# A gated delta layer with experts: two solves on DVE, blanks through ACT's queue, the order of the weight loads, and a second buffer of decay rows

## What was changed

The solve of the first and of the last pair (`at_edge`) goes to DVE; the other six stay on POOL. The stores of blank rows are issued from ACT's queue, at the first 17 places that SCHEDULE has for them, instead of SP's. `late` is placed behind the last chunk's `au` and `su`, where it had been placed behind `ebload` of the last chunk but one. The decay rows `eb` get a second buffer and a semaphore for each, and are loaded two chunks ahead. All planned times are replaced, and the period PAIR goes from 94.99 to 93.38; within STEADY the first item of a pair moves from -62.3 to -48.4.

```diff
-PAIR = 94.99
+PAIR = 93.38
...
 GATES = [(("tap", 0, 2), [("gate", 1)]),
-         (("tap", 0, 3), [("gate", 2), ("gate", 3), ("tables", 0)] + [("dload", 0, c) for c in range(4)] + [("ebload", -1)]),
+         (("tap", 0, 3), [("gate", 2), ("gate", 3), ("tables", 0)] + [("dload", 0, c) for c in range(4)] + [("ebload", -2), ("ebload", -1)]),
...
-    out, step, before, ready = [], 0, {("oe", NC - 1), ("su", NC - 1), ("slot", NB - 3)}, {("base", NB - 3), ("ebload", NC - 2)}
+    out, step, before, ready = [], 0, {("oe", NC - 1), ("su", NC - 1), ("slot", NB - 3)}, {("base", NB - 3), ("au", NC - 1), ("su", NC - 1)}
...
+BLANKS = {item: t for t, item in enumerate([item for item in SCHEDULE if item[0] in ("blank", "blanks")][:NB + 1])}
...
+def at_edge(p):
+    return p in (0, NP - 1)
...
-        eb = hold(KR, C)
+        eb = (hold(KR, C), eb1)
...
# SP
-                if name == "ebload" and ix[0] + 1 < NC:
-                    n = ix[0] + 1
-                    wait(sp, S["kqs_out"], 2 * n)
+                if name == "ebload" and ix[0] + 2 < NC:
+                    n = ix[0] + 2
+                    wait(sp, S["kqs_out"], 2 * (n - 1))
                     for hp in range(2):
-                        sp.dma_start(eb[half(hp), :, :], tab[1, n * KR:(n + 1) * KR, half(hp)].unsqueeze(0).broadcast_to(
-                            [C, KR, C])).then_inc(S["eb_in"], 16)
+                        sp.dma_start(eb[n % 2][half(hp), :, :], tab[1, n * KR:(n + 1) * KR, half(hp)].unsqueeze(0).broadcast_to(
+                            [C, KR, C])).then_inc(s_eb[n % 2], 16)
...
-                if name == "blank" and ix[0] < 2:
-                    blank_ranks(ix[0])
-                if name == "blanks" and ix[0] + 2 <= NB:
-                    blank_ranks(ix[0] + 2)
...
# POOL
-                if name == "el":
+                if name == "el" and not at_edge(ix[0]):
...
-                    pool.wait_ge(S["eb_in"], 32 * (n + 1))
+                    pool.wait_ge(s_eb[n % 2], 32 * (n // 2 + 1))
...
# ACT
+                if (name, *ix) in BLANKS:
+                    t = BLANKS[name, *ix]
+                    act.wait_ge(S["blank_sent"], 16 * (t + 1))
+                    act.dma_start(by_rank[t * P:(t + 1) * P, :, :],
+                                  blank.unsqueeze(1).broadcast_to([P, E, WIDE])).then_inc(S["blank_sent"], 16)
...
# DVE
+                if name == "el" and at_edge(ix[0]):
+                    p, j = ix
+                    rows, cols = H - 1 - j, j + 1
+                    step = EL * p + 2 * j
+                    t = solve_tmp[:, 0:rows * cols].rearrange("p (i k) -> p i k", i=rows)
...
+                    v.tensor_tensor(t, nl[:, j + 1:H, j:j + 1].broadcast_to([P, rows, cols]),
+                                    tl[:, j:j + 1, 0:cols].broadcast_to([P, rows, cols]), ALU.mult).then_inc(S["el"], 1)
+                    dve.wait_ge(S["el"], step + 1)
+                    v.tensor_tensor(tl[:, j + 1:H, 0:cols], tl[:, j + 1:H, 0:cols], t, ALU.add).then_inc(S["el"], 1)
```

More of the change, by code:

```diff
@@ new lines @@
+    "dload": [(-48.4, 0), (-45.6, 1), (-41.7, 2), (-33.8, 3)],
+    "nd": [(-36.7, 0), (27.1, 1), (30.8, 2), (35.3, 3)],
+    "proj": [(-31.5, 0, 0), (-30.5, 0, 1), (-26, 1, 0), (-25, 1, 1), (-21.2, 2, 0), (-20.2, 2, 1), (-11.6, 3, 0), (-10.5, 3, 1),
+          (-3.1, 4, 0), (-2, 4, 1), (-1, 5, 0), (0.1, 5, 1), (10.6, 6, 0), (11.6, 6, 1), (24, 7, 0), (25, 7, 1)],
+    "xload": [(-30.4,)],
+    "blank": [(-30.4,)],
+    "mul": [(-29.2, 0, 0), (-28.8, 0, 1), (-23.7, 1, 0), (-23.3, 1, 1), (-18.9, 2, 0), (-18.5, 2, 1), (-9.3, 3, 0), (-8, 3, 1),
+          (-0.2, 4, 0), (0.3, 4, 1), (1.3, 5, 0), (1.8, 5, 1), (12.8, 6, 0), (13.3, 6, 1), (26.2, 7, 0), (26.7, 7, 1)],
@@ new lines @@
+    "scan": [(-29.1, 0), (33.5, 1), (34.8, 2), (36.6, 3)],
+    "tap": [(-25.7, 0), (-20.4, 1), (-17.6, 2), (-7.3, 3), (4, 4), (7.5, 5), (14, 6), (27.5, 7)],
+    "silu": [(-22.7, 0), (-17.4, 1), (-4.6, 2), (-3.3, 3), (7, 4), (10.6, 5), (17.1, 6), (37.8, 7)],
+    "ss": [(-6.7, 0), (8.5, 1)],
+    "ssq": [(-4.4, 0), (12.2, 1)],
+    "rpow": [(24.2, 0), (32.4, 1)],
+    "kt": [(27.3, 0), (28.5, 1)],
+    "kn": [(31.1, 0), (31.8, 1)],
+    "kb": [(34.2, 0), (35.9, 1)],
+    "ke": [(36.3, 0), (37.2, 1)],
@@ new lines @@
+    "kk": [(41.3, 0), (42.4, 1), (48.5, 2), (56.4, 3)],
+    "nt": [(43, 0), (44.8, 1), (49.8, 2), (57.7, 3)],
+    "lg": [(59.6,)],
+    "kqs": [(60.9, 0), (129.8, 1), (131.9, 2), (147.9, 3)],
+    "ebload": [(60.9, 0), (129.8, 1), (132, 2), (147.9, 3)],
[25 rows of a table added]
+    "osq": [(150.6, 0), (176.1, 1)],
+    "nin": [(152.8, 0), (177.6, 1)],
+    "npow": [(156.4, 0), (186, 1)],
+    "yn": [(159.5, 0), (189.2, 1)],
+    "yt": [(162.8, 0, 0), (164.8, 0, 1), (190.9, 1, 0), (194.6, 1, 1)],
+    "yg": [(163.9, 0, 0), (165.6, 0, 1), (193.6, 1, 0), (198.3, 1, 1)],
@@ new lines @@
+    "op": [(167.6, 0), (203, 1)],
+    "x2": [(172, 0), (207.3, 1)],
+    "xin": [(172.1, 0), (207.3, 1)],
+    "lnp": [(174.2, 0), (214.9, 1)],
+    "xn": [(174.9, 0), (217.1, 1)],
+    "rmp": [(175.9, 0), (218.6, 1)],
+    "hh": [(176.7, 0), (219.3, 1)],
+    "base": [(176.7, 0), (219.4, 1)],
+    "hr": [(177.9, 0), (220.4, 1)],
+    "ht": [(179.6, 0), (222, 1)],
+    "htb": [(180.3, 0), (222.6, 1)],
+    "rt": [(183, 0), (223.7, 1)],
+    "mx": [(183.8, 0), (224.6, 1)],
+    "ex": [(184.8, 0), (225.3, 1)],
@@ L124 @@
+    "tk": [(186.7, 0), (227.3, 1)],
+    "rank": [(193.8, 0), (231.9, 1)],
+    "slot": [(197.1, 0), (234, 1)],
+    "send": [(199.1, 0), (235.3, 1)],
+    "blanks": [(199.2, 0), (235.3, 1)],
 }
 END_0 = {
-    "dload": [(-62.3, 0), (-56.7, 1), (-53.9, 2), (-51.1, 3)],
-    "proj": [(-51.6, 0, 0), (-50.5, 0, 1), (-47.2, 1, 0), (-46.2, 1, 1), (-43.5, 2, 0), (-42.4, 2, 1), (-30.1, 3, 0), (-29, 3, 1),
-          (-21.4, 4, 0), (-20.3, 4, 1), (-19.3, 5, 0), (-18.2, 5, 1), (-9, 6, 0), (-8, 6, 1), (-6.3, 7, 0), (-5.2, 7, 1)],
@@ L129 @@
[L129 to L147, removed]
@@ L148 @@
-    "ebload": [(42.5, 0), (115.1, 1), (120.4, 2), (126.8, 3)],
[25 rows of a table removed]
[L174 to L180, removed]
-    "x2": [(153.1, 0), (181.6, 1)],
-    "xin": [(153.2, 0), (181.7, 1)],
-    "lnp": [(154.9, 0), (197, 1)],
@@ L184 @@
-    "xn": [(155.6, 0), (199.2, 1)],
-    "rmp": [(156.9, 0), (201.7, 1)],
-    "hh": [(159.3, 0), (202.5, 1)],
-    "base": [(159.4, 0), (202.5, 1)],
-    "hr": [(160.5, 0), (206.5, 1)],
-    "ht": [(161.5, 0), (210.4, 1)],
-    "htb": [(162.6, 0), (213, 1)],
-    "rt": [(163.2, 0), (214.3, 1)],
-    "mx": [(164.6, 0), (215.1, 1)],
-    "ex": [(165.3, 0), (215.9, 1)],
-    "tk": [(167.3, 0), (218.4, 1)],
-    "rank": [(170, 0), (221.1, 1)],
-    "slot": [(171.8, 0), (222, 1)],
-    "send": [(173.6, 0), (224.1, 1)],
@@ L198 @@
-    "blanks": [(173.6, 0), (224.2, 1)],
+    "dload": [(-48.4, 0), (-45.6, 1), (-41.7, 2), (-33.8, 3)],
+    "nd": [(-36.7, 0), (27.1, 1), (30.8, 2), (35.3, 3)],
+    "proj": [(-31.5, 0, 0), (-30.5, 0, 1), (-26, 1, 0), (-25, 1, 1), (-21.2, 2, 0), (-20.2, 2, 1), (-11.6, 3, 0), (-10.5, 3, 1),
+          (-3.1, 4, 0), (-2, 4, 1), (-1, 5, 0), (0.1, 5, 1), (10.6, 6, 0), (11.6, 6, 1), (24, 7, 0), (25, 7, 1)],
+    "xload": [(-30.4,)],
+    "blank": [(-30.4,)],
+    "mul": [(-29.2, 0, 0), (-28.8, 0, 1), (-23.7, 1, 0), (-23.3, 1, 1), (-18.9, 2, 0), (-18.5, 2, 1), (-9.3, 3, 0), (-8, 3, 1),
+          (-0.2, 4, 0), (0.3, 4, 1), (1.3, 5, 0), (1.8, 5, 1), (12.8, 6, 0), (13.3, 6, 1), (26.2, 7, 0), (26.7, 7, 1)],
@@ new lines @@
+    "kk": [(41.3, 0), (42.4, 1), (48.5, 2), (56.4, 3)],
+    "nt": [(43, 0), (44.8, 1), (49.8, 2), (57.7, 3)],
+    "lg": [(59.6,)],
+    "kqs": [(60.9, 0), (129.8, 1), (131.9, 2), (147.9, 3)],
+    "ebload": [(60.9, 0), (129.8, 1), (132, 2), (147.9, 3)],
[25 rows of a table added]
+    "osq": [(150.6, 0), (174.2, 1)],
+    "nin": [(152.8, 0), (177.3, 1)],
+    "npow": [(156.4, 0), (179.4, 1)],
+    "yn": [(159.5, 0), (193.1, 1)],
+    "yt": [(162.3, 0, 0), (164.2, 0, 1), (194.8, 1, 0), (197.4, 1, 1)],
+    "yg": [(163.4, 0, 0), (165.1, 0, 1), (196.5, 1, 0), (199, 1, 1)],
@@ new lines @@
+    "op": [(166.8, 0), (211.4, 1)],
+    "x2": [(171.4, 0), (215.7, 1)],
+    "xin": [(171.4, 0), (215.8, 1)],
+    "lnp": [(172.9, 0), (217.2, 1)],
+    "xn": [(173.6, 0), (217.9, 1)],
+    "rmp": [(174.6, 0), (218.9, 1)],
+    "hh": [(175.4, 0), (219.7, 1)],
+    "base": [(175.5, 0), (219.7, 1)],
+    "hr": [(176.5, 0), (221.8, 1)],
+    "ht": [(177.6, 0), (223.1, 1)],
+    "htb": [(178.2, 0), (223.9, 1)],
+    "rt": [(178.8, 0), (226.3, 1)],
+    "mx": [(180.2, 0), (227.2, 1)],
+    "ex": [(180.9, 0), (227.9, 1)],
@@ L199 @@
+    "tk": [(182.9, 0), (229.9, 1)],
+    "rank": [(185.6, 0), (232.7, 1)],
+    "slot": [(187.6, 0), (233.7, 1)],
+    "send": [(188.9, 0), (235, 1)],
+    "blanks": [(189, 0), (235.1, 1)],
 }
 END_1 = {
-    "dload": [(-62.3, 0), (-56.7, 1), (-53.9, 2), (-51.1, 3)],
```

(109 more changed lines are left out.)

## The program it belongs to

```python
x = x + attn(layernorm(x))        # x: 2048 x 256, float32
x = x + ffn(layernorm(x))

# attn: projections, a causal convolution of 4 taps, silu, then for each of 16 heads over 2048 steps
S = S * exp(g_t)
delta = (v_t - k_t @ S) * b_t
S = S + outer(k_t, delta)
o_t = q_t @ S
# then a normed, gated output and a projection

# ffn: rmsnorm, 32 experts of which each token takes the best 4, and a shared expert
out = x + sum_k w_k * (silu(h @ w1_g) * (h @ w1_u)) @ w2 + (silu(h @ sg) * (h @ su)) @ sd
```

## Where the time went without the edit

| | |
|---|---|
| time, median of 3 (lowest to highest) | 1200.17 us (1197.48 to 1202.03) |
| the profiled execution's own time | 1201.85 us |
| its span | 1200.1 us |
| granted TensorE clock, mean | 0.857 |
| PE busy | 953.5 us, 79% |
| DVE busy | 672.2 us, 56% |
| ACT busy | 496.0 us, 41% |
| POOL busy | 700.3 us, 58% |
| from 400 to 500 us: PE, DVE, ACT, POOL busy | 90.09, 72.28, 48.83, 77.10 us |
| from 850 to 900 us: PE, DVE, ACT, POOL busy | 19.67, 11.35, 8.07, 10.34 us |
| chain that ended last | PE 43%, DVE 16%, POOL 16%, issue 13%, ACT 6%, DMA 4% |

### Profiler output for the unedited kernel

How to read it: one execution, slowest core, us unless ns; L and a number is a source line. 1 busy time by engine, 2 the same in 40 slices (tenths; PEclk the granted TensorE clock), 3 DMA queues, 4 the chain that set the end, 5 groups by cost and what they waited for, 6 DMA issues and landing times.

```text
span 1200.1 us, 32030 instructions
## 1 busy us (share of the span) xinstructions
PE 953.5 (79%) x12359; PEld 801.7 (67%) x12359; DVE 672.2 (56%) x1579; ACT 496.0 (41%) x933; POOL 700.3 (58%) x907
## 2 busy tenths in 40 slices
PE   4878698988989998898888989756713989999970
PEld 2856687877877887687778778645611557777760
DVE  6376377677677766756765775551411443333337
ACT  5625444544535454454443535214210234444430
POOL 3048758959858867865984885694300115545550
PEclk8688798888989878888887978976866989999995
DMA  6836035066337618606622761760079734444419
GB/s 227 231 74 166 10 73 154 30 163 165 97 94 165 169 33 218 173 16 174 175 71 73 173 168 28 183 174 25 26 300 366 199 97 120 128 127 124 129 45 350
DMA packets 181826, 165.33 MB, mean 138 GB/s; under 512 B 75427, under 2 KB 174124, under 8 KB 180784
## 3 DMA queue, kind: packets, MB, share of 16 engines
q1 hardware_dynamic: 171744, 144.33, 43.2%
q0 software_dynamic: 7632, 16.87, 4.2%
q10 hardware_dynamic: 2304, 2.10, 0.5%
HBM read 65.76 MB, written 101.55 MB: 139 GB/s over the span
## 4 chain that ended last, share of the span: by engine, by line
PE 43%; DVE 16%; POOL 16%; issue 13%; ACT 6%; DMA 4%; another core or an unknown queue 1%; SPq 0%; DVEq 0%; POOLq 0%; ACTq 0%
PE ps L1596 6%; POOL arena L786 5%; POOL arena L783 5%; PE ps L1377 5%; PE ps L1529 3%; PE ps L1441 3%; PE ps L1619 2%; PE ps L1499 2%; PE ps L1512 2%; PE ps L1587 2%; DVE arena L1115 2%; PE ps L1490 2%; PE ps L1480 2%; PE ps L1460 2%; PE ps L1470 2%
## 5 line engine op out<-in xcount | busy, mean ns | idle before, releaser
L1115 DVE SCALAR_TENSOR_TENSOR arena<-ps,cw,arena 128x256 f32<-128x256 f32 x384 | 154.5, 475 | 28.2 <-ACT arena L903 28.2
L1377 PE MATMUL ps<-work,arena 128*128 128x259 f32 x512 | 154.4, 455 | 11.2 <-DVE arena L1115 5.3
L786 POOL TENSOR_TENSOR arena<-arena 128x31 f32<-128x31 f32 (+15 forms) x248 | 145.1, 585 | 19.4
L838 POOL DMA_INDIRECT picked<-work x95 | 93.6, 985 | 100.2 <-DVE work L1294 57.9
L783 POOL TENSOR_TENSOR arena<-arena 128x31 f32<-128x31 f32 (+15 forms) x248 | 129.0, 520 | 16.5
L1377 PEld LDWEIGHTS ps<-work,arena 128*128 128x128 f32 x512 | 111.9, 229 | 37.1 <-issue 7.0
L1284 DVE TENSOR_TENSOR work<-work,ps 128x128 f32<-128x128 f32 (+1 forms) x111 | 34.1, 307 | 177.9 <-ACT work L1014 155.1
L799 POOL TENSOR_TENSOR work<-arena,work 128x512 f32<-128x512 f32 x64 | 73.0, 1161 | 63.9 <-DMA work<-tab 63.9
L1596 PE MATMUL ps<-arena,work 128*128 x380 | 101.9, 391 | 7.7 <-issue 7.7
L827 POOL DMA_INDIRECT slotted<-hr,slots x64 | 63.5, 992 | 53.1 <-DVE slots L1251 37.8
L1014 ACT ACTIVATE work<-ps 128x128 f32<-128x128 f32 (+1 forms) x111 | 32.5, 293 | 146.6 <-PE ps L1587 78.0
(11 more groups left out here) (221 smaller groups left out, 2196.4 us busy)
## 6 DMA issues: line engine op xcount, KB each, us to landing
slotted<-blank SPq DMA_DIRECT2D x17, 4128.0 KB
arena<-in_w SPq DMA_DIRECT2D x2, 6528.0 KB, 31.6
work<-slotted SPq DMA_DIRECT2D x95, 129.0 KB
arena<-tab SPq DMA_DIRECT2D x64, 128.0 KB, 4.5
work<-tab SPq DMA_DIRECT2D x64, 128.0 KB
arena<-picked SPq DMA_DIRECT2D x16, 512.0 KB, 9.4
arena<-in_w_qkv SPq DMA_DIRECT2D x1, 2048.0 KB, 7.4
xin<-in_x SPq DMA_DIRECT2D x16, 128.0 KB, 2.1
```

What stands on the lines that cost most here:

```text
L786: g.tensor_tensor(tl[:, j + 1:H, 0:cols], tl[:, j + 1:H, 0:cols], t, ALU.add).then_inc(S["el"], 1)
L838: g.indirect_dma_start(out=picked, out_offset=bass.IndirectOffsetOnAxis(ap=to, axis=0), in_=yrow[:, j % SLOTS, :], in_offset=None, bounds_ ...
L1115: v.scalar_tensor_tensor(out=acc_, in0=bank_of("proj", p, s_, i)[:, k:k + W2], scalar=cw[:, u, k:k + 1], in1=acc_, op0=ALU.mult, op1=ALU.a ...
L1377: ins = mm(to[:, 0:WX], wqkv[:, k, m:m + P], xt2[:, p % 3, k, :], start=k == 0, stop=k == KD - 1)
```

## A guess before measuring

The prediction saw eight pairs of about 98 us with TensorE busy nearly nine tenths, then a 35.53 us wait for expert weights. It summed 1200 - 33 - 20 - 9 + 2 = 1140 us, range 1112 to 1168.

## Measured

The edit saved 3.0% of the run time.

The changed kernel takes 1161.92 us (1160.12 to 1165.72), the kernel before 1198.83 us beside it: a ratio of 0.9699 with a 95% interval of 0.9669 to 0.9728, 36.9 us less. The profiled execution has a span of 1160.6 us.

What follows compares the result with a forecast made beforehand.

Steps and rivals of the forecast that it cites:

- That term: Between last pair and experts: first expert weights start some 40 us sooner, shortening TensorE's 35.53 us standstill; 33 us off.
- The last solve: Last pair's solve, 49 us on the chain: on DVE about 21 us, perhaps 30; 20 us off.
- block tails that share DVE: Within the last solve on DVE: other work that raises the estimate from about 21 us to perhaps 30.
- way to slower: Blanks stall ACT about 10 us for most of sixteen, reordered pairs lose 5 us each; near 1220 us, chance slower 0.04.
- The first solve: First pair's solve, 95.06 to 130.77 us: moving it to DVE, shared with the next pair's tap groups, gives nothing.
- its own two terms: In the first solve on DVE: 21 us of solve operations plus 20 us for seven tap groups of the next pair.
- The second buffer: POOL's 63.9 us wait for decay rows, mostly hidden: may bring 9 us where the recurrence sets the pace.
- The blanks: Blank stores issued from ACT, each waiting for the one before, may hold up silu and evictions; 2 us net cost.
- three gains that were summed: Gains taken off 1200 us: 33 us for early weights, 20 for the last solve, 9 for the decay rows' buffer.

## Afterwards

### Why the forecast of faster held and most of its terms did not

- **The main cause.** The kernel is faster because the first 6.5 MB of expert weights are asked for at 836.99 us and no longer at 877.84, behind the load that waits for the last state update. A load that waits on a semaphore holds the loads behind it on SyncE's queue: before, the queue waited 36.7 us for that update, and the weights were asked for only when it was over. With that one move made alone in the kernel before, the time fell from 1196.97 to 1165.22 us; with the weights put back behind the waiting load in the changed kernel, the time was 1196.87 us, as before. The wait for weights ahead of the first expert product was 35.53 us before, 35.48 us with the weights put back, and nothing with the move. The forecast had 33 us for this; 31.8 were measured. That term was right in mechanism and size.

- **The last solve: a step that failed.** The forecast took 20 us off for it, from about 21 us for its 62 operations and up to 9 us for block tails that share DVE. The operations were priced well: in the window of the last solve DVE spends 10.5 and 12.1 us on them, 22.6 in all, where POOL spent 15.7 and 18.9 us before, 34.6 in all:

```profile
L1174 DVE TENSOR_TENSOR arena<-arena 128x31 f32<-128x31 f32 (+15 forms) x31 | 12.1, 390 | 1.1
L1171 DVE TENSOR_TENSOR arena<-arena 128x31 f32<-128x31 f32 (+15 forms) x31 | 10.5, 338 | 0.6
```

  So the faster engine gives 12 us of busy time, and some 3 us more in the gaps between steps, which the chains show as 0.07 us on POOL and 0.02 us on DVE. By the Trainium skill (VectorE: DVE Perf Modes, the section on the TRN2 errata) a `tensor_tensor` add of N fp32 elements takes (N+151)/0.96 ns, which for 62 operations of 176 elements on average makes an estimate of 21.1 us; the trace agrees within 7%, with 22.6. The Trainium skill (GPSIMD Engine Reference, section 3) gives POOL as 1.96 times slower than DVE for a `tensor_tensor` add of 2048 fp32 elements; these smaller operations show less, 34.6/22.6 = 1.53. What the forecast had wrong is the rest: of the solve's 43.9 us on DVE, 15.9 are DVE's other operations, mostly stages of two blocks, and 5.4 are waits. DVE meets its stages in the order of its queue, so a step of the solve waits where the stage ahead of it waits. With the old planned times put back into the changed kernel, one such wait, for TensorE, lasted 5.57 us, and the solve needed 52.4 us on DVE; with the solves put on POOL as well it needed 52.2. The two kernels took 1161.46 and 1161.52 us.

- **A cost that the forecast's sum left out.** It took the new planned times without a price; only its way to slower named one, 5 us a pair. They change the order in all eight pairs. The changed kernel with both edge solves back on POOL took 1175.96 us; with the old planned times put back too, 1161.52. Six pairs in the middle then take 100.6 us each with the new times and 98.3 with the old, though the new ones plan a shorter period. The last solve starts at 773.89 instead of 763.05 us and takes 58.7 instead of 52.2 us. The solves on DVE win these 14 us back in the new order, and so the two largest edits of the change, by lines, cancel. In the pairs (165 to 765 us) TensorE is busy 537 of 600 us either way, at a mean granted clock of 0.84 with the new times and 0.88 with the old, a mixture of the levels 2.4 and 1.2 GHz. In the changed kernel the clock falls in the middle of a pair (PE busy first, clock behind the five engines), and in the kernel before at a like place:

```profile
723.00:733.00 10.00, 10.00 (x48) 8.75 (x47) 4.71 (x8) 3.06 (x6) 9.22 (x15) 1.00 0.08 26
733.00:750.00 17.00, 15.81 (x395) 14.58 (x396) 11.69 (x30) 12.32 (x16) 12.52 (x11) 0.69 0.14 34
750.00:764.00 14.00, 11.61 (x198) 11.14 (x198) 7.08 (x16) 4.05 (x7) 3.95 (x4) 0.76 0.20 58
```

```profile
715.00:725.00 10.00, 10.00 (x48) 8.76 (x47) 7.66 (x15) 3.53 (x6) 8.14 (x13) 1.00 0.05 14
725.00:742.00 17.00, 16.59 (x424) 15.31 (x422) 7.88 (x12) 12.57 (x14) 9.37 (x9) 0.80 0.04 11
742.00:756.00 14.00, 9.98 (x218) 9.07 (x219) 11.33 (x29) 3.98 (x7) 6.67 (x7) 1.00 0.23 53
```

  In both, TensorE runs 48 long products in 10 us at the full level and then hundreds of short ones, with the clock partly at the lower level. So the fall itself is no mark of the new order; in these two pieces it is deeper and lasts longer there. Whether the new order lowers the clock, or the lower clock is how its waits show, was not separated; that stays open.

- **The first solve.** The forecast gave it nothing, since seven tap groups of the next pair share DVE with it; its own two terms made 41 us where it read 36 us for POOL (37 from the first step at 93.63 us), which is some 4 or 5 us of loss. The trace shows just that, 42 tap operations of 17.1 us beside 21.8 us of the solve, and the solve is done 3.6 us later than on POOL.

- **The second buffer.** The forecast took 9 us of POOL's 63.9 us of waiting. The wait went away, but alone the second buffer brought 3.8 us (1193.91 beside 1197.74): more of the wait was hidden than was taken.

- **The blanks.** The forecast had 2 us of cost. ACT waited 8.5 us in all for blanks in the changed kernel. With the late load, the second buffer and the blanks the kernel gained 36.2 us where the first two alone add up to 35.6: no cost is seen, but 2 us are less than these runs can tell. The forecast's way to slower had about 10 us of such waiting for most of sixteen blanks, and 5 us a pair for the new order, which cost 2.3. Its end, near 1220 us, also does not follow from its own terms: 1140 and 160 make 1300.

The forecast took 60 us off in all, 36.9 were measured. The time lies near the upper end of the range and is inside it by the range's width: of three gains that were summed, one came at its size. Of what is missing about 19 us are the last solve, which together with the first one and the new order brought nothing that can be told from the runs (36.9 us of gain with them, 36.2 without), 5 are the second buffer and 1 is the load of weights.

### What to carry to other kernels

Before moving work between engines, read in each DMA queue what stands ahead of the load that ends a long wait: a one-line move of a waiting load gave nearly all of this change. A chain moved to a faster engine gained here what its own operations and the gaps between them got shorter, some 15 us, and only in the order where that engine's queue had little between the steps that waits. A new order of stages has a price of its own, which a run with the old order and the same other edits shows; a shorter planned period does not promise a shorter one in the trace.

### What was not expected

Two solves moved to DVE won nothing that can be told in one order of stages (1161.46 and 1161.52 us) and 14 us in another (1161.92 and 1175.96), so a part's worth, tried alone, does not say what it is worth in the whole. And an equal busy share of TensorE, 537 of 600 us, hid 3% fewer products, the small ones, at a lower granted clock: the busy share did not show the slower order, the count of instructions and the clock did.
